# A hybrid layer on one core: GpSimd's filter taps start after VectorE's substitution

## The edit

GpSimd waits for b_X16 to reach HB - 1 = 15 before the first tap, after the wait for the copy of vT. Nothing else differs.

```diff
                 pool.wait_ge(b_trs, 1)
+                pool.wait_ge(b_X16, HB - 1)
                 taps = [("late", flB, firl, FL, i) for i in range(VTAPS, FL)]
                 for i in range(FS):
                     taps.insert(2 * i, ("short", fs, firs, FS, i))
```

## The program it belongs to

```python
att = jnp.where(tri, 0.0, -(kb @ jnp.swapaxes(k, -1, -2)))
for i in range(1, chunk):                      # the substitution, chunk = 32
    upd = jnp.einsum('bhnj,bhnjk->bhnk', att[..., i, :], att)
    att = att.at[..., i, :i].add(upd[..., :i])
att = att + jnp.eye(chunk, dtype=att.dtype)
u = att @ v
w = att @ kb                                   # then the recurrence over the chunks: scan(step, S0, (q, k, u, w))
...
fir_s = _causal_dwconv(vc, fir_short_w.reshape(H * DV, -1)).reshape(b, l, H, DV)   # 3 taps
fir_l = _causal_dwconv(vc, fir_long_w.reshape(H * DV, -1)).reshape(b, l, H, DV)    # 31 taps
gate_in = jnp.concatenate([hidden_states, fir_s.reshape(b, l, -1), fir_l.reshape(b, l, -1), delta_out.reshape(b, l, -1)], -1)
```

## The kernel as it stood

| engine | busy us | share of the span |
|---|---|---|
| TensorE, matmul | 883.9 | 75% |
| VectorE | 586.5 | 50% |
| ScalarE | 321.5 | 27% |
| GpSimd | 272.8 | 23% |

### One profiled run, no edit

How to read it: one execution, slowest core, us unless ns; L and a number is a source line. 1 busy time by engine, 2 the same in 40 slices (tenths; PEclk the granted TensorE clock), 3 DMA queues, 4 the chain that set the end, 5 groups by cost and what they waited for, 6 DMA issues and landing times.

```text
span 1180.3 us, 19199 instructions
## 1 busy us (share of the span) xinstructions
PE 883.9 (75%) x7913; PEld 638.7 (54%) x7994; DVE 586.5 (50%) x1791; ACT 321.5 (27%) x530; POOL 272.8 (23%) x257
## 2 busy tenths in 40 slices
PE   2455996957986698684897589787689686799598
PEld 1433774645554476463656367555456454556466
DVE  2446433497344544269534634438832448833433
ACT  1414331312131433031223333222213122213132
POOL 3301000394001100069100100119600129500100
PEclk9556998789996599787997679978899678898599
DMA  7000000000000000000000000000000000000000
GB/s 218 1 1 0 1 1 1 1 1 2 1 1 1 1 1 1 11 2 0 3 1 1 0 1 1 10 0 2 2 1 1 1 0 2 2 1 1 9 1 10
DMA packets 13148, 8.73 MB, mean 7 GB/s; under 512 B 2708, under 2 KB 12548, under 8 KB 13060
## 3 DMA queue, kind: packets, MB, share of 16 engines
q1 hardware_dynamic: 8900, 5.39, 1.6%
q10 hardware_dynamic: 4160, 2.10, 0.7%
HBM read 6.44 MB, written 1.05 MB: 6 GB/s over the span
## 4 chain that ended last, share of the span: by engine, by line
PE 49%; DVE 19%; issue 17%; POOL 6%; ACT 5%; SPq 2%; POOLq 1%; DVEq 0%; ACTq 0%
PE bank L805 14%; PE bank L905 5%; PE bank L782 3%; DVE acc L1180 3%; PE bank L783 3%; DVE scratch L1360 2%; POOL scratch L512 2%; DVE scratch L1357 2%; PE bank L967 2%; PE bank L781 2%; PE bank L751 2%; PE bank L946 2%; PE bank L976 2%; PE bank L993 1%; ACT h L572 1%
## 5 line engine op out<-in xcount | busy, mean ns | idle before, releaser
L805 PE MATMUL bank<-W,h 128*128 128x128 f32 x2048 | 296.1, 301 | 91.6 <-DVE acc L1180 87.1
L805 PEld LDWEIGHTS bank<-W,h 128*128 128x128 f32 x2048 | 276.1, 212 | 139.2 <-issue 117.3
L572 ACT ACTIVATE h<-bank,b1c 128x512 f32<-128x512 f32 x256 | 172.5, 687 | 455.6 <-PE bank L783 449.5
L1180 DVE SCALAR_TENSOR_TENSOR acc<-bank,comb,acc 128x128 f32<-128x128 f32 x480 | 134.6, 342 | 127.6 <-PE bank L805 127.2
L457 POOL TENSOR_TENSOR ssr<-ss,mhalf 128x8 f32<-128x8 f32 (+1 forms) x8 | 18.2, 2276 | 508.3 <-DVE ss L1113 508.3
L512 POOL TENSOR_TENSOR scratch<-scratch 128x512 f32<-128x512 f32 x88 | 112.9, 1283 | 7.3
L782 PE MATMUL bank<-xl,W1h 128*128 128x512 bf16 x253 | 105.0, 415 | 8.5 <-issue 6.3
L783 PE MATMUL bank<-xh,W1l 128*128 128x512 bf16 x253 | 104.9, 415 | 0.2
L781 PE MATMUL bank<-xh,W1h 128*128 128x512 bf16 x181 | 76.1, 420 | 0.2
L905 PE MATMUL bank<-WC,xT 128*128 128x384 f32 x128 | 63.1, 653 | 11.1 <-issue 6.1
L1405 DVE TENSOR_TENSOR Sbd<-bank,same 128x128 f32<-128x128 f32 x64 | 18.6, 291 | 87.8 <-PE bank L993 87.8
(11 more groups left out here) (256 smaller groups left out, 1210.9 us busy)
## 6 DMA issues: line engine op xcount, KB each, us to landing
W<-in_L_ffn_W ACTq DMA_DIRECT2D x4, 512.0 KB, 11.4
h<-in_L_ffn_W SPq DMA_DIRECT2D x1, 1024.0 KB, 5.7
TT<-in_L_ffn_W SPq DMA_DIRECT2D x1, 1024.0 KB, 7.8
out<-X SPq DMA_DIRECT2D x4, 256.0 KB, 2.3
Wf<-in_L_attn_b_W_fuse SPq DMA_DIRECT2D x1, 512.0 KB
Wq<-in_L_attn_a_Wq SPq DMA_DIRECT2D x1, 64.0 KB, 10.1
Wk<-in_L_attn_a_Wk SPq DMA_DIRECT2D x1, 64.0 KB, 6.1
Wv<-in_L_attn_a_Wv SPq DMA_DIRECT2D x1, 64.0 KB, 6.2
```

Source lines behind the costliest of these rows:

```text
L572: act.activation(h[:, e % 2, m, :], FH[m][:, :], ACT.Gelu, bias=b1c[:, e * HH + m:e * HH + m + 1]).then_inc(f_h, 1)
L805: mm = pe.matmul(tile(FY, t), tile(h[:, d % 2, m, :], t), W2[:, d, m, :], start=m == 0, stop=m == HH - 1)
L1180: ins = dve.scalar_tensor_tensor(acc[:, t, :] if d < E - 1 else xt(b, t), tile(FY, t), comb[:, t, d:d + 1], acc[:, t, :], ALU.mult, ALU.add)
```

## Measured

Change in run time: +2.7%.

The changed kernel took 1215.02 us (median of four runs, 1212.12 to 1219.06) against 1183.02 us before: ratio 1.0274, 95% interval 1.0242 to 1.0306. Slower, 1.0 us past the upper end of the predicted range. Four of the ten runs of a later kernel (half the delay), more than 1.5% above its fastest run, are left out of the ratio given for it. The profiled execution took 1216.21 us, with a span of 1214.8 us against 1180.3 us. The inserted line moves the numbers of all later lines up by one: L1402 of before is L1403.

The account below looks back on a forecast made before the run. VectorE was taken as the limit where the change acts. Taps overrunning their slack (10 us over four turns) and stretching beside VectorE's (another 10 us) made 20 us, counted as 19: predicted 1202 us, range 1189 to 1214.

Parts of the forecast that it names:

- The substitution gets faster: VectorE's substitution in delta turn 1: without GpSimd 0.98 us a step in place of 1.94, ending near 544.0, not 559.4.
- The gain is eaten by the wait: GpSimd's taps start 26.7 us later against 24.8 us of slack before the filter's addition; overruns total 10 us over four turns.
- The taps stretch beside VectorE's: GpSimd's taps beside VectorE's own: seven or eight such pairs stretch them by some 2.5 us a turn, another 10 us.
- the 20 of the sum: Over four delta turns: 10 us of taps overrunning their slack plus another 10 us of taps stretched beside VectorE's.
- What comes behind the wait: Recurrence after its halt at chunk 6: TensorE's clock may be lower, later work in a turn follows; no size given.
- a gain on TensorE: TensorE may gain a little from the earlier substitution, so 19 of the 20 us are counted.
- the 19 us of the forecast: Whole kernel: the predicted loss, counted as 19 of 20 us.
- The named way to the other side: Substitution ends 3 us earlier than estimated, GpSimd isn't stretched, TensorE's clock higher: 1178 us; faster by over 0.2% had chance 0.08.

## Afterwards

### Why the prediction was right on the direction and too low in size

**Main cause.** The changed kernel is 32 us slower (1215.02 against 1183.02) because GpSimd's taps, started only after the substitution, end after VectorE needs them in chunk 6 of the recurrence. VectorE sat idle 41.9 us for them over the four delta turns, where it had not waited before. The filter's addition came 2.1, 3.6, 5.6 and 6.1 us later within its turn, 17.4 us in sum, and TensorE came out of the halt at half its clock, which cost most of another 13.5 us. With the full delay but eight of GpSimd's 24 taps left out the kernel took 1144.63 us, and the old start with the same eight left out 1160.84; with all taps and half the delay, the median of all ten runs was 1172.2 us against 1180.82 before. So it is neither the delay nor what it does to VectorE that costs, but the end of the taps past the point of use.

**The substitution gets faster: right.** It was said to end 15.4 us sooner, at 544.0 us in delta turn 1. Less the later start of the turn it ended at 543.7. A step was put at 0.98 us; it took (551.25 - 533.90 - 3.9) / 14 = 0.96, where 3.9 us are other work between the steps: in this turn three groups of the experts' accumulation and one masked product. The reading that a product of 128x16 cannot need four times as long as one of 128x80 was sound: alone it takes 0.19 us and not 1.06. The Trainium skill (SBUF — State Buffer, SBUF: two separate sides) describes a pair of ports that VectorE and GpSimd lock in turn, in its words "an exclusive lock, not a bandwidth split"; this case's rows agree with taking turns, as the product's 1.06 us lies near the length of a GpSimd addition (1.27 us) and not near twice its own.

**The gain is eaten by the wait: right.** The start of the taps was put 26.7 us later, and it was 25.8 to 27.3 us later in the four turns. The slack of 22.8 to 25.3 us was read rightly as the interval from the last tap's end to the addition, and it was used up in each turn.

**The taps stretch beside VectorE's: right in kind, too high in size.** 2.5 us a turn were forecast; the taps took 49.3 to 49.4 us in place of 47.6 to 47.8, 1.5 to 1.7 more. The forecast added all of the new stretching to a duration that already held some: an undisturbed pair of product and addition takes 2.02 us, so 22 pairs and two first products of 0.75 us would take some 45.8 us (an estimate), 1.9 us less than the 47.7 beside the substitution. So the late addition came to 17.4 us and not the 20 of the sum.

**What comes behind the wait: the step that failed.** The prediction said that TensorE's clock "may be lower after it" and that "later work in a turn follows from there", gave this no time, and even took a microsecond off for a gain on TensorE. It cost 13.5 us: the stretch from the filter's addition to GpSimd's next power operation, which waits for the turn's last statistics, took 55.4, 55.5, 54.4 and 59.2 us where it had taken 52.4, 52.4, 52.4 and 53.9. In sum the recurrence accounts for all of it: from the addition to its last state update it took 28.6 us in each turn before, and 13.6 us more in sum after. After the halt TensorE ran at 0.50 of its clock (1.2 GHz of 2.4), and eight expert products took 2.08 us in place of 1.16 in chunk 7 of delta turn 1. With filler products on TensorE up to the end of the halt the clock was 1.00 behind it in three of the four turns and the kernel took 1202.27 us, although VectorE waited 18.54 us in turn 1. The Trainium skill (TensorE: Matmul & The Clock Gate, Why this matters for your kernels) says to avoid idle gaps on TensorE between bursts of matmuls, as the clock falls back to half after one. The changed kernel's turn 3 agrees: the clock was 1.00 in the recurrence up to the halt (1055 to 1059 us) and 0.50 behind its 11.93 us of idle on TensorE (1072 to 1087 us). In turn 1 the clock had fallen before the halt and was 0.50 on both sides of it. Adding 13.5 us to the 19 us of the forecast gives 1215.5, near the measured 1215.02, but that closeness is partly luck: the late addition was put some 3 us too high, and 3.7 us of the span arose outside the delta turns' two stretches, 2.1 of them ahead of the first delta turn, where nothing differs between the kernels.

**The named way to the other side didn't happen.** It needed the substitution to end 3 us sooner and the taps not to stretch: it ended 0.3 us sooner, and they stretched.

### What to carry to other kernels

When work is moved off a contended stretch, compare the delay with the slack that it has at its point of use, with the stretching it suffers in its new place; here 26.6 us stood against 24.8 us, and a delay of half the substitution turned the loss into a gain of about 1%. Price a new halt of a loop that runs on TensorE twice: once for the late arrival, and once for the half clock with which the loop goes on, 2.0 to 5.3 us each time here. The second price doesn't follow the length of the halt: with eight taps fewer a wait of 2.4 us cost 6.8 us behind it (35.4 us of recurrence against 28.6). A filler on TensorE paid only where it ran until shortly before the real work went on: with 6.03 us of idle behind it, it gave nothing, with 1.19 to 1.67 us the clock was full, and with 2.55 us eight expert products again took 2.08 us. Four turns don't make a rule of these lengths.

### What the runs showed of the hardware that was not expected

The clock fell to half in the recurrence while TensorE was far from idle: in delta turn 1 of the changed kernel it was 0.54 from 567 to 591 us with matmuls busy for 20.75 of 24 us, after one idle stretch of 1.87 us; the kernel before had 1.00 there with 12.76 of 15 us busy. The Trainium skill (TensorE: Matmul & The Clock Gate, Why this matters for your kernels) ties such a fall to an idle gap between bursts; the rows have only that short one ahead of the fall, and the clock then stayed low through a stretch that was mostly busy. What started the fall, and what kept it low, stays open. In the changed kernel it cost nothing, as VectorE waited 10.18 us at the end anyway. With half the delay it did lie on the path: a chunk took 4.17 us in one (563.53 to 567.70) and 2.51 us once the clock was back (579.07 to 581.58). The ten runs of that kernel spread over 24 us, the fastest with a mean granted clock of 0.849 and the slowest with 0.817; that they differ by these stretches isn't shown, as one of them was traced.

The two engines don't share the cost of their contention evenly. Beside VectorE's nine large taps, which went from 8.24 to 12.72 us, GpSimd's 48 us of taps grew by 1.7 us in all; small VectorE operations suffered most, 0.19 against 1.06 us.
